# Rows turned and staged one slot sooner, two shared units ahead of the token list, and a tail shared by three engines

**Profile.** The page is one execution under the profiler, slowest core; times in us unless marked ns, Lnnn a source line. Parts: engine busy times, 40 slices in busy tenths (PEclk is TensorE's granted clock), DMA queues, the critical chain, the costliest instruction groups (busy, mean ns, idle before and its releaser), DMA issues.

```text
span 295.4 us, 5216 instructions
## 1 busy us (share of the span) xinstructions
PE 189.1 (64%) x1488; PEld 147.5 (50%) x1488; DVE 202.5 (69%) x548; ACT 136.3 (46%) x333; POOL 68.0 (23%) x71
## 2 busy tenths in 40 slices
PE   0699937999973633687767775868698958400000
PEld 0354413788852433365666774757597857300000
DVE  3997687488888888838856663656487666206895
ACT  3689656367764405123245543435254355420323
POOL 0000040000100000525535553000056647740000
PEclk9999995699996555759979998899999999955555
DMA  6945746264566000202212222000012213229811
GB/s 212 349 169 144 224 133 185 84 200 126 168 187 193 19 0 2 71 19 71 82 44 73 73 75 69 2 2 2 0 55 92 95 52 107 90 91 340 262 53 55
DMA packets 16874, 31.56 MB, mean 107 GB/s; under 512 B 2512, under 2 KB 9808, under 8 KB 16848
## 3 DMA queue, kind: packets, MB, share of 16 engines
q1 hardware_dynamic: 13776, 22.84, 24.9%
q0 software_dynamic: 3072, 8.39, 8.9%
HBM read 24.93 MB, written 6.29 MB: 106 GB/s over the span
## 4 chain that ended last, share of the span: by engine, by line
PE 35%; DVE 27%; DMA 11%; ACT 9%; issue 8%; ACTq 5%; POOL 2%; DVEq 1%; POOLq 0%; SPq 0%
PE bank L455 19%; DMA front<-in_experts 6%; ACTq L1401 5%; DVE w_lo L751 4%; PE bank L525 4%; DVE middle L1156 4%; PE bank L511 3%; DVE front L1026 3%; PE bank L490 2%; POOL choice_rows L432 2%; PE bank L576 2%; DVE rings L1053 2%; DMA out<-rings 2%; ACT rings L1431 1%; ACT w_hi L1211 1%
## 5 line engine op out<-in xcount | busy, mean ns | idle before, releaser
L1053 DVE TENSOR_SCALAR rings<-bank 128x512 f32<-128x512 f32 x36 | 24.9, 691 | 28.9 <-PE bank L455 28.9
L425 POOL DMA_INDIRECT logit_work<-x_rows,token x32 | 31.1, 973 | 52.5 <-PE bank L566 26.7
L432 POOL DMA_INDIRECT choice_rows<-cst,home x32 | 31.5, 984 | 50.3 <-DVE cst L1080 39.2
L751 DVE SCALAR_TENSOR_TENSOR w_lo<-front,w_hi 128x768 f16<-128x768 f32 x33 | 34.2, 1046 | 7.0 <-ACT w_hi L1211 6.8
L1380 ACT ACTIVATE rings<-bank 128x256 f16<-128x256 f32 x32 | 12.3, 384 | 51.8 <-PE bank L613 43.4
L455 PE MATMUL bank<-w_hi,oh 128*128 x128 | 25.3, 284 | 13.7 <-DVE oh L1047 13.4
L1211 ACT ACTIVATE w_hi<-front 128x768 f16<-128x768 f32 x33 | 27.7, 838 | 10.0 <-DMA front<-in_experts 9.8
L455 PE MATMUL bank<-w_hi,logit_work 128*128 x128 | 23.9, 275 | 6.5 <-DVE logit_work L1047 6.5
L1385 ACT ACTIVATE middle<-bank 128x256 f32 x64 | 24.4, 382 | 4.5 <-ACT middle L1385 4.5
L455 PE MATMUL bank<-rings,w_hi 128*128 128x128 f16 x256 | 25.5, 222 | 0.0
L455 PE MATMUL bank<-rings,w_lo 128*128 128x128 f16 x128 | 23.6, 222 | 0.0
(11 more groups left out here) (182 smaller groups left out, 460.3 us busy)
## 6 DMA issues: line engine op xcount, KB each, us to landing
front<-in_experts SPq DMA_DIRECT2D x33, 384.0 KB, 3.4
w_hi<-choice_rows SPq DMA_DIRECT2D x8, 512.0 KB, 7.3
front<-in_x SPq DMA_DIRECT2D x2, 512.0 KB, 4.6
x_rows<-z_sb SPq DMA_DIRECT2D x8, 128.0 KB, 3.3
out<-rings SPq DMA_DIRECT2D x8, 128.0 KB, 1.7
cst<-in_consts SPq DMA_DIRECT2D x1, 740.5 KB, 7.7
middle<-in_expand SPq DMA_DIRECT2D x1, 576.0 KB, 5.0
middle<-in_expand SPq DMA_DIRECT2D x1, 512.0 KB, 6.5
```

What stands on the lines that cost most here:

```text
L425: pool.indirect_dma_start(xg[:, j % AHEAD, :], None, x1_dram.ap(), bass.IndirectOffsetOnAxis(ap=token[:, j:j + 1], axis=0)).then_inc(gath[ ...
L432: pool.indirect_dma_start(y_dram.ap(), bass.IndirectOffsetOnAxis(ap=home[:, j:j + 1], axis=0), y_sb[:, j % 4, :], None).then_inc(homed[j % ...
L751: dve.scalar_tensor_tensor(out=w_lo[:, cols], in0=w_in[:, e % RING, :], scalar=UP, in1=w_hi[:, cols], op0=ALU.mult, op1=ALU.subtract).then ...
L1053: dve.tensor_scalar(gu[:, u % 2, :], bank[GU[u % 2]][:, :], ALPHA * UP, -ALPHA * UP, ALU.min, ALU.max).then_inc(clipped, 1)
```

**Timings so far.**

| | us |
|---|---|
| median of 3 runs | 298.34 |
| the profiled execution, its own time | 297.18 |
| span of its trace | 295.4 |
| PE busy | 189.1 |
| DVE busy | 202.5 |
| ACT busy | 136.3 |
| GpSimd busy | 68.0 |

**Computes.**

```python
# Attention layer on x (2, 512, 256), summed up:
#   h = layernorm(x) * gamma + beta; fused = h @ expand.T
#   geglu = linear * gelu(pre_gelu); attn = softmax(q k^T scale + mask) @ value
#   out = concat(geglu_local, attn) @ project.T;  it returns x + out
# Feed-forward, word for word but for lines left out:
logits = flat @ router_w.T
scores = jnp.sqrt(jax.nn.softplus(logits))
_, idx = jax.lax.top_k(scores + expert_bias, K)
topv = jnp.take_along_axis(scores, idx, axis=1)
topv = topv / (topv.sum(axis=-1, keepdims=True) + 1e-20)
...
def body(acc, xs):
    wg, wu, wd, p = xs
    return (acc + p[:, None] * _clamped_swiglu(flat, wg, wu, wd), None)
out, _ = jax.lax.scan(body, jnp.zeros_like(flat), (gate_w, up_w, down_w, probs.T))
out = out + _clamped_swiglu(flat, shared_gate_w, shared_up_w, shared_down_w)
...
x = _layernorm(x + _L0_attn_ref(x, ...))
x = _layernorm(x + _L0_ffn_ref(x, ...))
```

**Change tried.**

- The rows of a routed unit are turned three slots ahead of its gate and up (two for the first two units), and copied into place at the end of the slot two ahead of it.
- Gate and up of shared units 0 and 1 come before the token list on PE, and the low halves of the shared rows are computed on GpSimd.
- The step rows are read directly after the token list; homes and shares move to slot 7.
- ACT reads 16 row numbers in one call in place of 8 calls of two.
- In the tail ACT weighs two of the four rows of a tile, GpSimd adds these two, and DVE adds the other two and the sum. The inverse roots and the polish are done for two tiles at once, and the accumulators have four buffers in place of two.

The diff, without the declarations of semaphores and one hunk, in which the last instruction of `shares` signals `shares_ready`:

```diff
--- before.py
+++ after.py
@@ -31,6 +31,7 @@
 WIDE = ROWS + W
 SHARED = T // 2
 UNITS = SHARED + PAIRS
+EARLY = 2
 DIV_SHIFT = 7
 FAR = 1.0e30
 EPS = 1e-5
@@ -192,8 +193,10 @@
         h16 = [w[:, parts_from + DC * NEXP:EW * WE].rearrange("p (c n) -> p c n", c=DC) for w in (w_hi, w_lo)]
 
         yg = w_hi[:, 0:2 * T * K * D].bitcast(F32).rearrange("p (j d) -> p j d", d=D)
-        acc = s_sb[:, :, 0:D]
-        fin = p_sb[:, :, 0:D]
+        weighted = part_of(front, 0, [2, 2, D])
+        two_sum = part_of(front, 4 * D, [2, D])
+        acc = part_of(front, 6 * D, [4, D])
+        fin = part_of(front, 10 * D, [2, D])
 
         ident = cst[:, C_ID:C_ID + P]
...
@@ -336,8 +342,12 @@
 
         def turned_in(slot):
 
-            pair = slot + 2 - SHARED
-            return range(twos_needed(pair - 1), twos_needed(pair)) if 0 <= pair < PAIRS else range(0)
+            pairs = [p for p in range(PAIRS) if slot == (p + 1 if p >= 2 else p + 2)]
+            return [b for p in pairs for b in range(twos_needed(p - 1), twos_needed(p))]
+
+        def staged_in(slot):
+
+            return [p for p in range(PAIRS) if slot == (p + 2 if p >= 2 else p + 3)]
 
         def turned_back_in(slot):
 
@@ -413,6 +423,11 @@
             pool.wait_ge(exp_ready, T)
             pool.tensor_copy(idt[:, :, :], iota16[:, 0:TILES].unsqueeze(2).to_broadcast([P, TILES, T * K])).then_inc(counted, 1)
 
+            for u in range(SHARED):
+                pool.wait_ge(xsh_ready, u + 1)
+                toks = slice(u * 2 * P, (u + 1) * 2 * P)
+                pool.tensor_tensor(xs[:, DC:2 * DC, toks], x1T[:, :, toks], xs[:, 0:DC, toks], ALU.subtract).then_inc(xsl_ready, 1)
+
             pool.wait_ge(x1_stored, 16 * (T + 1))
             pool.wait_ge(wlo_ready, EW)
             pool.memset(xd[:, :, ROWS:WIDE], 0.0).then_inc(pad_ready, 1)
@@ -432,6 +447,12 @@
                 pool.indirect_dma_start(
                     y_dram.ap(), bass.IndirectOffsetOnAxis(ap=home[:, j:j + 1], axis=0),
                     y_sb[:, j % 4, :], None).then_inc(homed[j % 4], 16)
+
+            for t in range(T):
+                pool.wait_ge(weighted_ready, 2 * t + 2)
+                if t >= 2:
+                    pool.wait_ge(taken, t - 1)
+                pool.tensor_tensor(two_sum[:, t % 2, :], weighted[:, t % 2, 0, :], weighted[:, t % 2, 1, :], ALU.add).then_inc(two_ready, 1)
 
         @block.tensor
         def _(pe):
@@ -684,12 +705,14 @@
             rank_mm(0)
             rank_mm(1)
             starts_mm()
-            token_list_mm()
-
             pe.wait_ge(wlo_ready, EW)
             pe.wait_ge(y1_ready, T)
             pe.wait_ge(x1t_ready, T)
             pe.wait_ge(r_dve, 6)
+            for u in range(EARLY):
+                shared_gate_up_mm(u)
+            token_list_mm()
+            step_rows_mm()
 
             experts_of = {}
             BLOCK = 8
@@ -705,14 +728,13 @@
 
             for s in range(LAST_SLOT):
                 pair = s - SHARED
-                if s == 2:
-                    step_rows_mm()
+                if pair == 0:
                     pe.wait_ge(te_loaded, 2)
                 if 0 <= pair < PAIRS and pair % BLOCK == 0:
                     step_values(pair)
-                if s < SHARED:
+                if EARLY <= s < SHARED:
                     shared_gate_up_mm(s)
-                elif s < UNITS:
+                elif SHARED <= s < UNITS:
                     gate_up_mm(s, experts_of[pair])
                 for b in turned_back_in(s):
                     turn_back(b, s)
...
@@ -1013,12 +1035,6 @@
                 link(dve.tensor_tensor(listed[:, 1:K, :], listed[:, 1:K, :], choice[:, :, :], ALU.add))
                 link(dve.tensor_reduce(home_f[:, :], listed[:, :, :].rearrange("p k j -> p j k"), AX, ALU.add))
                 dve.tensor_copy(home[:, :], home_f[:, :]).then_inc(home_ready, 1)
-
-            def low_shared(u):
-
-                dve.wait_ge(xsh_ready, u + 1)
-                toks = slice(u * 2 * P, (u + 1) * 2 * P)
-                dve.tensor_tensor(xs[:, DC:2 * DC, toks], x1T[:, :, toks], xs[:, 0:DC, toks], ALU.subtract).then_inc(xsl_ready, 1)
 
             def low_rows(b):
                 dve.wait_ge(xth_ready, b + 1)
@@ -1107,34 +1123,31 @@
             count_steps()
             find_slots()
             list_operands()
-            low_shared(0)
             step_experts()
             token_list()
-            for u in range(1, SHARED):
-                low_shared(u)
+            step_rows()
 
             for s in range(LAST_SLOT):
-                if s == 1:
-                    homes()
-                    chosen_scores(0)
-                if s == 2:
-                    step_rows()
-                    shares()
                 if s < UNITS:
                     clip(s)
                 for b in turned_in(s - 1):
                     low_rows(b)
-                if SHARED <= s + 1 < UNITS:
-                    stage(s + 1)
                 if 1 <= s <= UNITS:
                     low_h_of(s - 1)
                 if s < UNITS:
                     gate_times_up(s)
+                for pair in staged_in(s):
+                    stage(SHARED + pair)
                 if 0 <= s - 3 < SHARED:
                     shared_rows(s - 3)
                 for b in turned_back_in(s):
                     if b % 2 == 0:
                         take_back(b)
+                if s == 1:
+                    chosen_scores(0)
+                if s == SHARED + 3:
+                    homes()
+                    shares()
             dve.wait_ge(shared_ready, SHARED)
 
             done = [0]
@@ -1144,44 +1157,52 @@
                 done[0] += 1
                 return done[0]
 
-            def add_expert(t, k, before):
-                a = acc[:, t % 2, :]
-                if k == 0:
+            def add_part(t, i, before):
+
+                a = acc[:, t % 4, :]
+                if i == 0:
                     dve.wait_ge(yg_in[t], 16)
-                if k == 0 and t >= 2:
-
-                    dve.wait_ge(fin_ready, t - 1)
-                if k > 0:
+                    if t >= 4:
+
+                        dve.wait_ge(fin_ready, t - 3)
+                else:
                     dve.wait_ge(tail, before)
-                return mark(dve.scalar_tensor_tensor(
-                    out=a, in0=yg[:, t * K + k, :], scalar=pk[:, t, k:k + 1],
-                    in1=x1[:, t, :] if k == 0 else a, op0=ALU.mult, op1=ALU.add))
-
-            def polish_part(t, i, before):
-
-                v, r, a, c = mv[:, t, 1:2], rs[:, t:t + 1], nt[:, t, 0:1], nt[:, t, 1:2]
+                if i < 2:
+                    return mark(dve.scalar_tensor_tensor(
+                        out=a, in0=yg[:, t * K + 2 + i, :], scalar=pk[:, t, 2 + i:3 + i],
+                        in1=x1[:, t, :] if i == 0 else a, op0=ALU.mult, op1=ALU.add))
+                dve.wait_ge(two_ready, t + 1)
+                dve.tensor_tensor(a, a, two_sum[:, t % 2, :], ALU.add).then_inc(taken, 1)
+
+            def polish_part(g, i, before):
+
+                two = slice(2 * g, 2 * g + 2)
+                v, r, a, c = mv[:, two, 1:2], rs[:, two].unsqueeze(2), nt[:, two, 0:1], nt[:, two, 1:2]
                 if i == 0:
-                    dve.wait_ge(rstd3_ready, t + 1)
+                    dve.wait_ge(rstd3_ready, g + 1)
                     return mark(dve.scalar_tensor_tensor(out=a, in0=v, scalar=EPS, in1=r, op0=ALU.add, op1=ALU.mult))
                 dve.wait_ge(tail, before)
                 if i == 1:
                     return mark(dve.scalar_tensor_tensor(out=c, in0=a, scalar=-0.5, in1=r, op0=ALU.mult, op1=ALU.mult))
                 if i == 2:
                     return mark(dve.scalar_tensor_tensor(out=r, in0=c, scalar=1.5, in1=r, op0=ALU.add, op1=ALU.mult))
-                dve.scalar_tensor_tensor(out=a, in0=mv[:, t, 0:1], scalar=-1.0, in1=r,
+                dve.scalar_tensor_tensor(out=a, in0=mv[:, two, 0:1], scalar=-1.0, in1=r,
                                          op0=ALU.mult, op1=ALU.mult).then_inc(norm_ready, 1)
 
-            added = polished = None
-            for t in range(T + 1):
-                for i in range(K):
-                    if t < T:
-                        added = add_expert(t, i, added)
-                    if t >= 1:
-                        polished = polish_part(t - 1, i, polished)
-                if t < T:
-                    dve.wait_ge(tail, added)
-                    dve.wait_ge(tail, mark(dve.bn_stats(bst[:, t, :], acc[:, t % 2, :])))
-                    dve.bn_aggr(mv[:, t, :], bst[:, t, :]).then_inc(var3_ready, 1)
+            dve.wait_ge(shares_ready, 1)
+            polished = None
+            for t in range(T):
+                added = None
+                for i in range(2):
+                    added = add_part(t, i, added)
+                    if t >= 2:
+                        polished = polish_part(t // 2 - 1, t % 2 * 2 + i, polished)
+                add_part(t, 2, added)
```

(53 more changed lines are left out.)

**Predicted.** It took DVE's own work, 3.1 us a slot, to bound the routed slots and GpSimd's scatters to be the floor near the end; 8 + 1.5 + 8 + 4 - 1.5 + 1 = 21 us gained gave 278 us, range 270 to 287.

**Effect.** The kernel now needs 7.7% less time.

| | before | after |
|---|---|---|
| median, us | 298.70 (297.92 to 299.86, 4 runs) | 275.67 (275.15 to 276.26, 4 runs) |
| profiled execution, its own time | 297.18 | 275.53 |
| span of its trace | 295.4 | 273.4 |
| PE / DVE / ACT / GpSimd busy | 189.1 / 202.5 / 136.3 / 68.0 | 185.0 / 196.1 / 141.9 / 79.0 |

The ratio of after to before is 0.9227, 95% interval 0.9189 to 0.9264, which is 23.0 us. (The kernel before has four runs here, one more than ahead of the forecast.) The busy times of PE and DVE fall by 4.1 and 6.4 us and those of ACT and GpSimd rise, so most of the gain was waiting.

What follows compares the result with a forecast made beforehand.

Steps and rivals of the forecast that it cites:

- Both large sources: Expert stage: rows turned and staged one slot sooner, 8 + 1.5 us; ACT's row numbers read in fewer loads, 8 us.
- a limit: Routed slots: with DVE's subtraction off the chain, DVE's own work becomes the limit, at 3.1 us a slot against 3.59.
- the start: Before the routed units: early shared units and step rows start the first about 4 us earlier; moved homes and shares cost 1.5.
- the tail: End of kernel: fewer DVE sums and half the polish, against waits for roots of pairs and bunched last finishes; 1 us gained.
- the earlier slots: Routed slots: turning and staging one slot sooner gains 8 us over 16 slots, and 1.5 us in the few after.
- The single load: ACT's row-number reads: one load for eight saves 2.8 us per block, 11 in four; 8 counted because GpSimd's scatters become the floor.
- its rival: Start and tail, within the 301 us case: GpSimd's slow subtractions and sums hold up both; chance of slower 0.03.
- The way to the other side: Whole kernel: slots stay bound by DVE and gathers, GpSimd delays start and tail, last stores add latency; 301 us, slower 0.03.

**Why the prediction was right.**

It forecast 278 us with a range of 270 to 287; the kernel takes 275.67 us, down from 298.70. Both large sources were named rightly. That the total came within 2.3 us is in part luck, since a limit was wrong and the loads, the start and the tail were each off by 1 to 2.3 us. The main cause is two waits of about equal size in the stage of the routed experts, and as far as the runs can tell their prices add up. First, ACT read its row numbers in eight register loads of 0.49 us, four times, and one load of 1.09 us takes their place: with the eight loads put back alone the kernel took 287.7 us, 0.957 of before against 0.923, so they are worth 10.3 us (give or take 3). Second, DVE's subtraction of the low halves and the copies behind it stood between two PE blocks: with the old slots put back alone the kernel took 285.3 us, 0.953 of before, so the earlier slots are worth 9.1 us (give or take 2.4). With both put back it took 295.6 us, 0.987 of before, so the two together are worth 19.1 us (give or take 2.5), and all the rest 4.0.

Point by point:

- **The earlier slots, forecast at 8 + 1.5 us: 9.1 measured, by a limit that was wrong for most slots.** The forecast took DVE's subtraction off the chain and put DVE's own work in its place, at 3.1 us a slot. DVE's work is 2.9 us a slot only while it also adds up the rows of the shared units, 0.60 us each in four slots. In a plain routed slot it is 2.36 us, and PE's 2.64 us is the limit. The slots are not equal either: some wait for register loads, for rows or for the moved homes and shares. Over 16 slots the average is 3.03 us, against 3.67 with the old slots put back. This average is near 3.1 for other reasons than the forecast's, and that is luck.
- **The single load, forecast at 8 of 11 us: 10.3 measured by putting the eight back, 12.1 by adding the single load alone to the kernel before** (286.1 us, 0.959). This is the largest term that was mis-sized. The forecast held 3 us back because GpSimd's 32 scatters, at 1.27 us each, would be the floor near the end. But only one of the four stops falls among the scatters, and these took 45.7 us before, so even that one had most of its room: the single load alone brought them to 42.6 us, near the 41 us that the forecast itself had worked out. The floor comes near only at the very end: in the changed kernel all but two of the last 15 scatters start 0.30 us after the one before. The forecast also left the clock out: behind two of the four stops of the kernel before, PE had idled for 2.1 to 2.3 us and its granted clock fell from 1.00 to 0.50, and a block of matmuls took 2.75 us in place of 1.50. What this cost by itself no run shows.
- **The start, forecast at 4 less 1.5 us.** With both large parts put back, 4.0 us of the gain are left, and no gain from the tail could be measured, so the start is worth about that, with an uncertainty of over 2 us. No run takes the start back alone; its parts are seen in the traces. GpSimd no longer waits 6.8 us after its fourth gather for the first turning of rows, which began at 129.0 us and now begins at 124.5. The homes and shares in the later slot take 1.95 us of DVE on the chain (146.25 to 148.20). And a cost that the forecast had only in its rival is real: GpSimd's subtractions stretched three operations of DVE, by 2.8 us in sum, between the router and the token list. With the subtractions moved back to DVE these three took their old times, and that stretch was 2.1 us shorter.
- **The tail, forecast at 1 us: nothing.** With the old tail put back the kernel took 275.5 us, 0.918 of before, which cannot be told from the changed kernel. The forecast had the losses right in kind, that DVE waits for the roots of pairs and that the last four finishes are bunched, and too small: DVE stops twice for 1.06 us, ACT waits 1.34 us for a free output buffer, and 6.1 us pass from the last aggregate to the end in place of 4.1. This uses up the 1.5 us by which the sums up to the last aggregate became shorter.
- **The way to the other side, 301 us, did not come about.** It needed slots that stay bound by DVE, subtractions and sums of GpSimd slow enough to hold up the start and the tail, and late last stores. The subtractions did hold up the start, by 2.8 us, and the last stores came late, but from the first gather to the first scatter the kernel became 23.3 us shorter.

**What to carry to other kernels.**

Count the register loads in an engine's program as work of that engine: one call that reads sixteen numbers took 1.09 us, eight calls that read two each took 4.0 us, and in an in-order program such a stop held up, one after the other, the engines that waited for the next instruction. Where a chain crosses from PE to ACT to DVE and back within one slot, try moving that work one slot ahead: here a routed slot went from 3.59 us, the length of the chain, to 2.64 us, the work of the busiest engine. To say what the limit will be, add up each engine's work in a plain slot and in a slot with extra work apart. The tail shared by three engines gained nothing that could be measured, because two of them stopped in program order for results of another; look at such stops, and at what still has to be done after the last sum.

**What the runs showed of the hardware.**

- A register load of 16 numbers on ACT took 1.09 us and one of two numbers 0.49 us, so fourteen more numbers cost 0.60 us. The Trainium skill, "DMA: Bandwidth & Descriptors", section on latency and other measured facts, gives about 600 ns as the floor of a tensor load; here the median of 32 such loads is 0.493 us, so the measurement stands below it.
- While GpSimd subtracted in SBUF, in instructions of 1.15 to 1.20 us, DVE operations with two inputs there took 1.14 and 1.12 us in place of 0.29, and a cast of 16 numbers per partition took 1.29 in place of 0.17, but MAX8 in the same stretch kept its 0.18 us. The cast ended at 106.97 us, when GpSimd's memset did (106.94). The Trainium skill, "SBUF — State Buffer", section "Who interferes with whom", says that a DVE instruction with two SBUF inputs contends with a GpSimd instruction that reads SBUF, that the ports they share are an exclusive lock, and that casts are among the operations that can take both of DVE's ports. The trace agrees for the two-input operations and for the cast, and the stretching vanishes when the subtractions are on DVE.
- The same subtraction (128x512, f32 to f16) took 1.17 us on GpSimd (median of four) and 0.68 us on DVE, and the sum of two 128x256 f32 tiles 0.74 us against 0.42.
- In the kernel before, PE did nothing for 2.1 us, from 180.7 to 182.8 us, at a granted clock of 1.00; from 182.8 to 185.6 us the granted clock was 0.50, its lower level of 1.2 GHz, and 12 matmuls took 2.75 us in place of 1.50. From 187.7 us on a block took 1.50 us again.
